# Another order of one batch's operations in an attention and expert tower

## What was changed

Each engine's calls of one batch stand in another order, and the places that a wait counts to are changed with it. The scores are computed in the order 1, 0, 3, 2 (before: 1, 0, 2, 3), the probabilities are turned in the order 1, 0, 3, 2 (before: 0, 1, 2, 3), and both halves of h are turned one right after the other. The PSUM banks of scores, turned probabilities, turned h and context are dealt out anew, with a new semaphore, h_kept, for the copy of h out of its bank. The number and the sizes of the operations stay as they are.

```diff
@@ -539,14 +539,15 @@
 
     A, F, O_BANK = (PS[0], PS[1], PS[6]), PS[2:6], PS[7]
 
-    SCORE_BANK, TURN_BANK, H_BANK, CONTEXT_BANK = (0, 2, 1, 2), (0, 1, 2, 1), (0, 2), (0, 1)
-
-    SCORE_PLACE, MAX_PLACE, EXP_PLACE = (2, 1, 3, 4), (2, 1, 3, 4), (2, 1, 3, 4)
-    DIVIDE_PLACE, TURN_PLACE, HI_PLACE, LO_PLACE = (2, 1, 3, 4), (1, 2, 3, 4), (1, 2, 3, 4), (1, 2, 4, 3)
+    SCORE_BANK, TURN_BANK, H_BANK, CONTEXT_BANK = (2, 0, 0, 1), (2, 1, 2, 0), (1, 0), (2, 1)
+
+    SCORE_PLACE, MAX_PLACE, EXP_PLACE = (2, 1, 4, 3), (2, 1, 4, 3), (2, 1, 4, 3)
+    DIVIDE_PLACE, TURN_PLACE, HI_PLACE, LO_PLACE = (2, 1, 4, 3), (2, 1, 4, 3), (2, 1, 4, 3), (1, 2, 4, 3)
 
     weights_here = sem("weights_here")
     h_here = sem("h_here")
     x_turned = sem("x_turned")
+    h_kept = sem("h_kept")
 
     moments_ready = [sem("x_moments_ready"), sem("y_moments_ready")]
     scale_ready = [sem("x_scale_ready"), sem("y_scale_ready")]
@@ -656,22 +657,23 @@
                         sp.dma_start(W["h"][:], T["h_t"][:, bass.ds(b, 1), :, :].rearrange("a o m h -> a (o m) h"))\
                             .then_inc(h_here, DMA)
 
+                if u is not None:
+                    turn_y(u, 1)
+                if v is not None:
+                    store(v, 0)
                 if a is not None:
                     load_h(a)
-                if u is not None:
-                    turn_y(u, 0)
-                if v is not None:
-                    turn_gated(v, 1)
-                if u is not None:
-                    turn_y(u, 1)
-                if t is not None:
+                if t is not None:
+                    turn_x(t, 0)
                     turn_x(t, 1)
-                    turn_x(t, 0)
                 if u is not None:
                     turn_gated(u, 0)
                 if v is not None:
-                    store(v, 0)
                     store(v, 1)
+                if t is not None:
+                    turn_y(t, 0)
+                if u is not None:
+                    turn_gated(u, 1)
 
             run(sp, step)
             sp.wait_ge(stored, DMA * HC * B)
@@ -716,22 +718,18 @@
                         load_ups(ups[FIRST_UPS:])
                         pool.dma_start(W["down"][:], D["w2"].rearrange("e f d -> f e d")).then_inc(weights_here, DMA)
 
-                if t is not None:
-                    if not first(t):
-                        norm(t, 0, 1)
+                if u is not None:
+                    low(0, u, 1)
+                if v is not None:
+                    norm(v, 1, 1)
+                    low(1, v, 0)
+                    low(1, v, 1)
+                if t is not None:
+                    norm(t, 0, 0)
+                    norm(t, 0, 1)
+                    low(0, t, 0)
                 if u is not None:
                     norm(u, 1, 0)
-                if t is not None:
-                    low(0, t, 1)
-                if u is not None:
-                    norm(u, 1, 1)
-                    low(1, u, 0)
-                    low(1, u, 1)
-                if a is not None:
-                    norm(a, 0, 0)
-                    if first(a):
-                        norm(a, 0, 1)
-                    low(0, a, 0)
 
             run(pool, step)
 
@@ -747,11 +745,11 @@
                     if i == 0 and not first(b):
                         pe.wait_ge(h2_ready, HC * b - 1)
                     if i == 1:
-                        pe.wait_ge(x_whole_ready, HC * b + 2)
-                    if i == 2 and not first(b):
+                        pe.wait_ge(h_kept, HC * b + 2)
+                    if i == 2:
+                        pe.wait_ge(exp_ready, LC * b + 1)
+                    if i == 3 and not first(b):
                         pe.wait_ge(h2_ready, HC * b)
-                    if i == 3:
-                        pe.wait_ge(exp_ready, LC * b + 1)
                     rows = slice(i * P, (i + 1) * P)
                     bank = A[SCORE_BANK[i]][:]
                     for c in range(HC):
@@ -768,9 +766,9 @@
                     if i == 1:
                         pe.wait_ge(exp_ready, LC * b + 3)
                     if i == 2:
+                        pe.wait_ge(p_lo_ready, LC * b + 1)
+                    if i == 3:
                         pe.wait_ge(exp_ready, LC * b + 4)
-                    if i == 3:
-                        pe.wait_ge(p_lo_ready, LC * b + 2)
                     for j in range(LC):
                         last = transpose(nc, A[TURN_BANK[i]][:, j * P:(j + 1) * P], W["probs"][:, i, j * P:(j + 1) * P],
                                          ident, start=(j == 0), stop=(j == LC - 1))
@@ -781,9 +779,9 @@
                         pe.wait_ge(h_here, DMA * b)
                     h = T["h_t"][:, 0, :, :] if first(b) else W["h"][:]
                     if c == 0 and not first(b):
-                        pe.wait_ge(p_lo_ready, LC * b - 3)
+                        pe.wait_ge(p_lo_ready, LC * b - 2)
                     if c == 1 and not first(b):
-                        pe.wait_ge(p_lo_ready, LC * b)
+                        pe.wait_ge(p_lo_ready, LC * b - 1)
                     for m in range(M):
                         last = transpose(nc, A[H_BANK[c]][:, m * P:(m + 1) * P], h[:, m, c * P:(c + 1) * P], ident,
                                          start=(m == 0), stop=(m == M - 1))
@@ -794,10 +792,10 @@
                         pe.wait_ge(p_lo_ready, LC * b + LC)
                         for n in range(2):
                             pe.wait_ge(xt_here[n], DMA * b + DMA)
-                    if c == 0 and not final(b):
+                    if c == 0:
+                        pe.wait_ge(p_lo_ready, LC * b + 4)
+                    if c == 1 and not final(b):
                         pe.wait_ge(x_hi_ready, HC * b + 3)
-                    if c == 1:
-                        pe.wait_ge(p_lo_ready, LC * b + 3)
                     bank = A[CONTEXT_BANK[c]][:]
                     for j in range(LC):
                         hi, lo = W["xt_hi"][:, c, j, :], W["xt_lo"][:, c, j, :]
@@ -842,37 +840,36 @@
                     last.then_inc(down_ready, 1)
 
                 if t is not None:
-                    turn_h(t, 1)
-                if u is not None:
-                    context(u, 0)
-                    context(u, 1)
-                if v is not None:
-                    up(v, 1, 0)
-                    up(v, 1, 1)
-                if t is not None:
-                    scores(t, 1)
-                    scores(t, 0)
-                    scores(t, 2)
-                if v is not None:
-                    down(v, 0)
-                if t is not None:
-                    scores(t, 3)
-                    turn_probs(t, 0)
-                    turn_probs(t, 1)
+                    turn_probs(t, 3)
                 if u is not None:
                     up(u, 0, 0)
+                    router(u, 0)
+                    router(u, 1)
+                if t is not None:
+                    turn_probs(t, 2)
+                if u is not None:
+                    up(u, 0, 1)
                 if a is not None:
                     turn_h(a, 0)
-                if u is not None:
-                    router(u, 0)
-                    router(u, 1)
-                if t is not None:
-                    turn_probs(t, 2)
-                    turn_probs(t, 3)
-                if u is not None:
-                    up(u, 0, 1)
+                    turn_h(a, 1)
                 if v is not None:
                     down(v, 1)
+                if t is not None:
+                    context(t, 0)
+                    context(t, 1)
+                if u is not None:
+                    up(u, 1, 0)
+                    up(u, 1, 1)
+                if a is not None:
+                    scores(a, 1)
+                    scores(a, 0)
+                    scores(a, 3)
+                    scores(a, 2)
+                if u is not None:
+                    down(u, 0)
+                if a is not None:
+                    turn_probs(a, 1)
+                    turn_probs(a, 0)
 
             run(pe, step)
 
@@ -899,7 +896,7 @@
                     act.wait_ge(moments_ready[0], HC * b + c + 1)
                     if first(b):
                         act.wait_ge(x_turned, HC)
-                    S.activation(row(b, c), A[H_BANK[c]][:], ACT.Copy)
+                    S.activation(row(b, c), A[H_BANK[c]][:], ACT.Copy).then_inc(h_kept, 1)
 
                 def normalised(n, b, c, to):
                     act.wait_ge(norm_ready[n], HC * b + c + 1)
@@ -935,40 +932,39 @@
                     S.activation(W["warm"][:], T["minus_half"][:], ACT.Exp)
 
                 if t is not None:
+                    high(0, t, 0)
+                    whole(0, t, 1)
+                    high(0, t, 1)
+                    keep_h(t, 1)
+                if u is not None:
+                    high(1, u, 0)
+                if v is not None:
+                    silu(v, 1, 0)
+                if u is not None:
```

(160 more changed lines are left out.)

## What the kernel has to compute

```python
h = token_mix(x, log_dt, log_w_real, w_imag)        # (32, 256, 512), all batches, made first
for b in range(32):                                 # the tower; below it one batch
    x = layernorm(h[b])                             # (256, 512)
    p = softmax(x.T @ x)                            # (512, 512): four rows of 128
    h[b] = h[b] + x @ p.T                           # context, two halves of 128 rows
    y = layernorm(h[b])
    s = y @ router_w.T                              # 8 experts, the best two, softmax over them
    g = silu(y @ w1[e]) * (y @ w3[e])               # bfloat16, FF = 128
    h[b] = h[b] + sum_e gate[e] * (g @ w2[e])       # the result, float32
```

## Where the time went without the edit

| what | before |
|---|---|
| median of three runs | 1002.13 us |
| the profiled execution's own time | 1002.43 us |
| its span in the profile | 1000.3 us |
| TensorE busy | 894.4 us (89%) |
| VectorE busy | 847.7 us (85%) |
| ScalarE busy | 653.4 us (65%) |
| GpSimd busy | 394.0 us (39%) |
| load of h, 512 KB, from issue to landing (median of 31) | 3.2 us |

### Profiler output for the unedited kernel

How to read it: one execution, slowest core, us unless ns; L and a number is a source line. 1 busy time by engine, 2 the same in 40 slices (tenths; PEclk the granted TensorE clock), 3 DMA queues, 4 the chain that set the end, 5 groups by cost and what they waited for, 6 DMA issues and landing times.

```text
span 1000.3 us, 21178 instructions
## 1 busy us (share of the span) xinstructions
PE 894.4 (89%) x5376; PEld 520.5 (52%) x5376; DVE 847.7 (85%) x2222; ACT 653.4 (65%) x1141; POOL 394.0 (39%) x617
## 2 busy tenths in 40 slices
PE   0009999957999999999999999999999999999996
PEld 0009999933555555555555555555555555555542
DVE  7998999935888888888888888888888888888884
ACT  5716666645777667767777776676777776676752
POOL 1336666663333333333333333333333333333320
PEclk9999999978999999999999999999999999999999
DMA  1002222187343333334434444444433333333433
GB/s 37 0 11 59 67 64 63 52 100 132 85 106 105 105 105 105 105 105 115 115 106 117 123 116 115 114 112 113 113 105 105 105 105 105 105 105 105 112 99 105
DMA packets 237167, 95.52 MB, mean 95 GB/s; under 512 B 215392, under 2 KB 224992, under 8 KB 237152
## 3 DMA queue, kind: packets, MB, share of 16 engines
q1 hardware_dynamic: 227664, 92.20, 35.1%
q0 software_dynamic: 9488, 3.15, 2.9%
HBM read 15.09 MB, written 16.78 MB: 32 GB/s over the span
## 4 chain that ended last, share of the span: by engine, by line
PE 74%; DVE 1%; DMA 1%; issue 1%; ACT 0%; POOLq 0%; DVEq 0%; SPq 0%; ACTq 0%
PE bank L830 21%; PE bank L841 11%; PE bank L64 8%; PE bank L804 6%; PE bank L805 6%; PE bank L806 6%; PE bank L759 5%; PE bank L760 5%; PE bank L761 5%; PE bank L816 1%; DVE hidden L1046 0%; DMA hidden_t<-hidden 0%; DMA yt<-y 0%; DVE p_lo L1013 0%; DVE h_t L1058 0%
## 5 line engine op out<-in xcount | busy, mean ns | idle before, releaser
L830 PE MATMUL bank<-up,yt 128*128 128x512 bf16 x1024 | 236.7, 379 | 2.3 <-DMA yt<-y 1.5
L518 PE MATMUL mix<-p,q 128*128 128x128 f32 x512 | 103.5, 284 | 78.7 <-DVE q L475 78.7
L830 PEld LDWEIGHTS bank<-up,yt 128*128 128x128 f16 x1024 | 100.0, 98 | 109.5 <-DMA yt<-y 1.9
L699 POOL TENSOR_SCALAR scale<-moments 128x1 f32<-128x1 f32 x128 | 28.3, 221 | 323.8 <-DVE moments L987 323.4
L1046 DVE SCALAR_TENSOR_TENSOR hidden<-bank,gates,silu 128x128 bf16<-128x128 f32 x512 | 143.7, 344 | 9.6 <-ACT silu L896 9.5
L891 ACT ACTIVATE p_hi<-bank 128x512 f16<-128x512 f32 x128 | 69.6, 595 | 110.8 <-PE bank L64 110.7
L1000 DVE TENSOR_REDUCE neg_max<-bank 128x1 f32<-128x512 f32 x128 | 88.2, 689 | 48.3 <-PE bank L761 48.3
L841 PE MATMUL bank<-down,hidden_t 128*128 128x512 bf16 x512 | 121.5, 380 | 3.6 <-DMA hidden_t<-hidden 2.0
L518 PEld LDWEIGHTS mix<-p,q 128*128 128x128 f32 x512 | 79.0, 195 | 84.0 <-issue 83.9
L759 PE MATMUL bank<-x_hi 128*128 128x512 f16 x256 | 98.7, 386 | 9.4 <-POOL x_lo L713 7.4
L518 PE MATMUL mix<-p,q_part 128*128 128x128 f32 x512 | 100.4, 278 | 0.0
(11 more groups left out here) (147 smaller groups left out, 1760.8 us busy)
## 6 DMA issues: line engine op xcount, KB each, us to landing
out<-h_t SPq DMA_DIRECT2D x64, 256.0 KB, 2.1
h<-h_t SPq DMA_DIRECT2D x31, 512.0 KB, 3.2
c<-in_c SPq DMA_DIRECT2D x128, 64.0 KB, 2.2
up<-in_w POOLq DMA_DIRECT2D x16, 128.0 KB, 6.9
down<-in_w POOLq DMA_DIRECT2D x1, 1024.0 KB, 12.6
yt<-y SPq DMA_TRANSPOSE x64, 2.7
hidden_t<-hidden SPq DMA_TRANSPOSE x64, 2.7
xt_lo<-x_lo SPq DMA_TRANSPOSE x32, 2.8
```

The costliest lines, as they stand in the source:

```text
L518: last = nc.tensor.matmul(PS[2 * p + s][:, h * P:(h + 1) * P], W[term][s][:, h, :, :].rearrange("p a1 a0 -> p (a1 a0)"), W["p"][p][:, :, s ...
L830: last = mm(F[2 * half + w][:], W["yt"][:, c, 0, k, :], W["up"][:, k, half, w, :], start=(k == 0), stop=(k == LC - 1))
```

## Measured

Slower: a run takes 0.55% more time than it did.

The changed kernel takes 1007.32 us (median of 6 runs, 1005.52 to 1011.18) against 1002.12 us before: a ratio of 1.0055, with a 95% interval from 1.0038 to 1.0072. It is about 5 us slower where 3 us less was forecast. The profiled execution took 1011.18 us, the highest of the six, so the stretches of its trace add up to more than the median difference.

A forecast was written before the change was run, and what follows sets the result against it. The prediction took TensorE to bound the kernel where the change acts; 4.3 us saved in the first batches minus 1.1 us lost at the end made 3.2 us less, 998.9 us, predicted as 999 us, range 995 to 1006.

The forecast's parts named there:

- TensorE bounds the loop, and the change can only lose there by opening a wait: Loop over batches: TensorE busy all of 200 us, 23.79 us per batch; no matmuls removed, so only a new wait could lose.
- the forecast's sum: Whole kernel: 4.3 us saved in the first batches minus 1.1 us lost at the end, 3.2 us less, 998.9 us.
- the load of h lands too late: Loop: h, expected about 0.5 us early, lands 0.3 us late in some 29 batches; 9 us lost, 1007.5 us.
- a late division of row 3: Loop: this division ending too late would do the same as a late h load; about 0.3 us of room.
- 4.3 us saved while the first batches fill: First batches: context product 2.4 us earlier, second batch's scores about 3 us, its probabilities 1.3 us sooner still; 4.3 us saved.
- 1.1 us lost at the end, by the result of batch 30 ahead of the first gated product: End, VectorE: batch 30's half 1 result precedes batch 31's gated products, starting them about 1.1 us later, through the last store.

## Looking back

### Why the prediction was wrong, and what the runs showed

**The main cause.** The changed order made the loop 0.22 us longer for each batch (24.00 us against 23.78), about 6 us in all. VectorE's division of score row 1 now fell beside a subtraction on GpSimd and took 1.14 us where it otherwise takes 0.49. That pushed back the division of row 3, and TensorE, which had no idle time in the loop before, waited for it in every batch. With that one division placed earlier the kernel took 1000.96 us (the changed one 1007.32, before 1002.12 to 1002.89, the medians beside each group of runs), and the loop was back at 23.78 us. With GpSimd's subtraction cut from 512 to 64 columns and the order untouched it took 1000.65 us. With TensorE's loop jump moved away from the wait it took 1007.34 us, so the jump is not the cause. The Trainium skill, page "SBUF — State Buffer", section "Who interferes with whom", says that VectorE and GpSimd share a pair of ports, that whichever issues first holds it for its whole instruction, and that a tensor_scalar in a two-port mode contends while a tensor_reduce on trn2 doesn't. The trace agrees with the holding: in 31 batches the division began 0.29 to 0.40 us into GpSimd's operation and in each it ended 0.28 us behind it, and row maxima beside the same operation kept their 0.69 us. That the division runs in a two-port mode no run here shows.

**"TensorE bounds the loop, and the change can only lose there by opening a wait": right.** It did open one, where the forecast's sum had put nothing for the loop. The busy time is a poor witness of it: TensorE was busy for 200.00 us of a 200 us window before, for 199.10 after, and for 199.95 with the loop jump moved and the same 24.00 us for a batch.

**"Strongest way to the other side: the load of h lands too late; a late division of row 3 would do the same, with about 0.3 us of room": the kind of wait was foreseen, the room was wrong.** This is the step that failed: the sum took the division of row 3 as in time. The load was in time: issued at 602.48, it landed 3.2 us later, 0.3 us before the turn of h at 606.05. The room of 0.3 us for the division was counted with 0.49 us for every division, the length (0.48 or 0.49) of 124 of the 128 divisions before. Moved to another time, one of them met GpSimd and took 0.65 us more: 0.3 us of room became a wait of about 0.2 us, the counts being rough. The trace of before had the warning in one row: a division that began 0.34 us before the end of GpSimd's operation took 0.62 us. The other divisions beside it began only 0.07 us before its end and kept their 0.49 us. That the forecast named 1007.5 us for a late load and 1007.32 was measured is luck (998.9 and 29 times 0.3 make 1007.6 besides): it was to be 9 us lost in the loop, by another operation, and it was about 6 us there and more than forecast at the end.

**"4.3 us saved while the first batches fill": the waits shrank, but the sum left out a new wait and the clock.** TensorE's waits on p_lo fell from 3.7 to 0.8 us and the one before the second batch's scores from 2.1 to 1.1. The first context product came 2.5 us earlier (2.4 forecast), the second batch's scores 3.3 us (3 forecast; 234.11 against 237.44), and its context product 5.2 us. But the second half of the context now writes the bank from which ScalarE still reads the next batch's turned h, and waits 1.1 to 1.2 us in each of the first two batches (2.3 us in all, 0.7 before), as the timeline of the changed kernel shows:

```profile
230.22 0.39 PE L802 MATMUL bank<-p_hi,xt_hi 128*128 128x512 f16 x1 [1.13 <-ACT x_hi L905]
...
251.50 0.39 PE L802 MATMUL bank<-p_hi,xt_hi 128*128 128x512 f16 x1 [1.18 <-ACT x_hi L905]
```

So 3.6 us were left at the third batch. Part of them goes with the granted clock, which the forecast didn't count, and so the close agreement of these steps is in part luck. From 218 to 245 us it was 0.87 before and 1.00 after. In the trace of before, six matmuls of the first context product start 0.4 us behind the one ahead of them and not 0.2, and so do nine of the second batch's scores; by these starts an estimate of the cost is 2.9 us. The kernel with the loop jump moved had one such stretch (0.93 in the same window), and its third context product started 1.4 us later than the changed kernel's. Whether the fuller work of TensorE keeps the clock up, or the executions differ by chance, wasn't tried. The gain in time is measured all the same: with both losses removed the kernel took 998.71 us, 3.9 us less than before.

**"1.1 us lost at the end, by the result of batch 30 ahead of the first gated product": the delay right, the loss too small.** The last up products wait 1.98 us for that gated product, where the old order leaves 0.89: those are the 1.1 us. But with the old order restored in the last batches alone the kernel took 1004.50 us, 2.8 us less, and 2.3 us less where the division had been moved too (998.71 against 1000.96). The rest was not traced to one cause. The granted clock may have a part in it: in the window from 975 to 990 us of the two traces it is 1.00 before and 0.77 after:

```profile
975.00:990.00 15.00, 11.24 (x64) 4.80 (x62) 7.33 (x35) 5.73 (x9) 1.47 (x2) 1.00 0.38 93
```

```profile
975.00:990.00 15.00, 11.38 (x55) 4.76 (x55) 6.00 (x28) 7.79 (x12) 3.32 (x5) 0.77 0.41 105
```

(The first is before, the second after.) TensorE works part of that stretch at 1.2 and not 2.4 GHz. Part of the low clock is not the fault of this order: a pause of 2.4 us before the up products of batch 31 stands in every variant with the changed TensorE order (1.5 before), and a half-clock stretch stays in the kernel with the old end too (0.89 in the same window). The clock also differs between executions of one kernel: those of the changed kernel took 1005.5 to 1006.0 us at a mean granted clock of 0.991 to 0.995, and 1008.6 to 1011.2 us at 0.988 to 0.990. How the 2.8 us divide between the order and the clock wasn't tried; in the profiled executions of the four kernels with the new end, the stretch from the last context product to the end of the span took 37.2 to 40.9 us, and in the two with the old end restored 35.5 and 35.9.

**The sum.** By the medians, placing the division earlier gave back 6.4 us (1007.32 against 1000.96) and the end a further 2.3; what the change gains without them is 3.9 us. That makes 4.8 us lost, and 5.2 us were measured, with medians of before that differ by 0.8 us between the groups of runs.

### What to carry to other kernels

In a loop in which TensorE has no idle time, a new order pays only in the first and last batches, and every wait it opens is paid once for each batch, here 0.2 us times 28. When an operation of VectorE is moved, look at what GpSimd does at its new time and not at its mean length: a neighbour can more than double it (0.49 to 1.14 us). A busy share near 100% doesn't prove that nothing waits (199.95 of 200 us, with 0.2 us lost in each batch); compare the length of a batch. When first batches or an end come out faster or slower, compare the granted clock there before the order gets the credit. A gap of TensorE at a loop jump is easily blamed on the jump; moving the loop boundary with the order kept tells the two apart.

### What the runs showed of the hardware

- A division (tensor_scalar, 128x512 f32, SBUF to SBUF) on VectorE that starts 0.3 us into GpSimd's 1.16 us tensor_tensor takes 1.13 to 1.15 us and not 0.49, and one that starts 0.4 us into it 1.04 us; in all 31 cases it ended 0.28 us behind GpSimd's operation. A row maximum from PSUM in the same place keeps 0.69 us.
- TensorE's wait for a late engine in the loop doesn't appear among the waits by engine: it is an "issue" gap of 0.23 to 0.24 us in the rows of the weight loads.
- The place of the loop jump in TensorE's order made no difference: 24.00 us for a batch with it beside the wait and with it two calls away.
